# Sweep 2 of a three-sweep graph kernel: products by halves of the array's rows, and a reordered turn between sweeps

### Which function is being tuned?

```python
T0 = x; T1 = adj @ x
T2 = 2 * (adj @ T1) - T0
T3 = 2 * (adj @ T2) - T1
out = T0 @ w[0] + T1 @ w[1] + T2 @ w[2] + T3 @ w[3] + bias
y = layernorm(x + out)
result = layernorm(y + 1.0 - 0.1 * y - 0.01 * sum(y * (adj @ y), axis=1))
```

### What was edited?

In sweep 2 each product of 128 rows becomes two products of 64 rows: rows 0 to 63 of the array into the bank `acc`, rows 64 to 127 into the bank `side` (`multiply_by_rows`). A row of sweep 2 is then gathered from both banks: ScalarE copies `acc` and VectorE adds `side` over 128 x 512 (`gather_rows`).

The second uses of the diagonals of rows 12 and 13 leave sweep 1 and stand in the turn, around those of rows 15 and 14; what rows 14 and 12 gain is turned in the second row of sweep 2 and added there. The last row of sweep 1 takes its diagonal block first. The yield of row 12 stands in another buffer (`sq[:, 1]`), and GpSimd copies the stage values of rows 12 and 13 to `raw`. The bare products that fill waits change in number (10 + 10 + 24 before, 8 + 8 after, and 32 new ones ahead of the first pair of sweep 3).

```diff
@@ -35,6 +35,8 @@
 
+AGAINS = 13, 15, 14, 12
+
 ALONE = 10, 11
@@ -213,11 +215,13 @@
         row = Row(DOWN, r, items, rows[-1] if rows else None, turn_at=turn_at, post_at=turn_at, again_at=turn_at + 1)
-        if 0 < r < nb - 1:
+        if r - 1 in AGAINS:
+            row.again_at = 2 * nb
+        elif r > 0:
             row.carry_at = turn_at + 3
         rows.append(row)
 
-    rows[-1].again_at = nb + 1
+    rows[-1].items.insert(0, rows[-1].items.pop())
     return rows
...
@@ -409,14 +413,15 @@
         row.yielded = n_read + 1
-        row.sums = numbered(bool(row.items) and row.sweep != UP2, 2 if row.carried else 1)
+        row.sums = numbered(bool(row.items), 2 if row.carried else 1)
         if row.carried:
             row.carried.again_turn, row.carried.finished = row.sums.turn, n_read
         if row is p.down[-1]:
-            row.again_turn, row.finished = len(p.taken), n_read + 1
-            row.before.again_turn, row.before.finished = len(p.taken), n_read + 2
-            p.taken.append(n_read + 2)
-            n_read += 2
+            for two in ((15, 13), (14, 12)):
+                for k, r in enumerate(two):
+                    p.down[r].again_turn, p.down[r].finished = len(p.taken), n_read + 1 + k
+                n_read += 2
+                p.taken.append(n_read)
     p.down3[-1].again_turn = len(p.taken)
...
@@ -557,6 +563,10 @@
             return max(b.number for b in p.opening if (b.r == r if c is None else b.c == c)) + 1
+
+        def yield_of(r):
+
+            return sq[:, 1] if r == nb - 4 else h[:, r % 2]
 
@@ -617,6 +627,12 @@
 
+            def gather_side(row):
+
+                act.wait_ge(s_plain, row.diagonal.number + 1)
+                act.wait_ge(*place_free(row.sums.turn))
+                act.activation(turn_in[low, row.sums.place, :], side[high, side_of(row), :], ACT.Copy).then_inc(s_turn_a, 1)
+
             def gather_again(row, part=high):
@@ -681,12 +697,14 @@
                 row_steps(row)
-            gather(p.down[-1])
-            gather_again(p.down[-2], low)
+            gather_side(p.down[15])
+            gather_again(p.down[13], low)
             for g in range(2):
                 round_half(p.up[0].items[0], g)
-            gather_again(p.down[-1])
+            gather_again(p.down[15])
+            gather_again(p.down[14])
             round_v1(nb - 1)
+            gather_again(p.down[12], low)
             for row in p.up[1:]:
@@ -727,14 +745,18 @@
                     pool.wait_ge(s_taken, p.down[r - 1].yielded)
-                    nc.gpsimd.tensor_copy(operand[:, r - 1, :, 0, 1, :], h[:, (r - 1) % 2]).then_inc(s_v2_high, 1)
+                    nc.gpsimd.tensor_copy(operand[:, r - 1, :, 0, 1, :], yield_of(r - 1)).then_inc(s_v2_high, 1)
                     pool.wait_ge(s_v2_high, r)
-                    nc.gpsimd.tensor_tensor(operand[:, r - 1, :, 1, 1, :], h[:, (r - 1) % 2], operand[:, r - 1, :, 0, 1, :],
+                    nc.gpsimd.tensor_tensor(operand[:, r - 1, :, 1, 1, :], yield_of(r - 1), operand[:, r - 1, :, 0, 1, :],
                                             ALU.subtract).then_inc(s_v2, 1)
+                if r - 1 in (12, 13):
+                    nc.gpsimd.tensor_copy(raw[:, r - 1], stage[:, (r - 1) % 2, :, 0]).then_inc(s_p1, 1)
                 if r < nb:
                     pool.wait_ge(s_x_act, nb + r + 1)
                     pool.wait_ge(s_x_dve, nb + r + 1)
-                    if r >= 2:
+                    if r - 2 in (12, 13):
+                        pool.wait_ge(s_p1, r - 13)
+                    elif r >= 2:
                         pool.wait_ge(s_taken, p.down[r - 2].finished)
...
@@ -772,6 +794,20 @@
             up_started = set()
+
+            def multiply_by_rows(b, t, n, first):
+
+
+                place = (b.r + 1) % 2
+                at = slice(t % half * wide, (t % half + 1) * wide)
+                rows = ((low, acc), (high, side))
+                for k, rest in ((0, False), (0, True), (1, False)):
+                    for part, bank in rows:
+                        a = a_low[part, b.slot, t * wide:(t + 1) * wide] if rest else a_high[part, n % HALVES, at]
+                        last = nc.tensor.matmul(bank[:, place, :], operand[part, b.c, t, k].rearrange("p s f -> p (s f)"), a,
+                                                start=first and t == 0 and k == 0 and not rest, stop=False,
+                                                skip_group_check=True)
+                return last
 
@@ -790,6 +826,9 @@
                     for t in range(g * half, (g + 1) * half):
+                        if row.sweep == UP2:
+                            last = multiply_by_rows(b, t, n, first)
+                            continue
                         part = slice((t - g * half) * wide, (t - g * half + 1) * wide)
@@ -892,9 +931,9 @@
 
-            def turn_again(row):
-
-                pe.wait_ge(s_again_in, row.agains)
+            def turn_again(row, other=None):
+
+                pe.wait_ge(s_again_in, max(row.agains, other.agains if other else 0))
                 transpose(row.again_turn)
@@ -905,7 +944,7 @@
                     once(s_y, "y", row.r + 1)
-                source = h[:, row.r % 2] if row.sweep == DOWN else raw[:, row.r]
+                source = yield_of(row.r) if row.sweep == DOWN else raw[:, row.r]
                 multiply_plain(source, row.diagonal, bank_of(row.sweep, row.r)[high], side[low, side_of(row), :], False, True
@@ -933,6 +972,8 @@
                     if done and k == row.turn_at:
+                        if done is p.up[0]:
+                            turn_again(p.down[14], p.down[12])
                         turn(done)
@@ -940,7 +981,7 @@
             pe.wait_ge(s_ready, 1)
-            idle(50)
+            idle(50, acc[:, 0])
             for row in p.down:
@@ -948,13 +989,16 @@
                 row_steps(row, p.down[row.r - 2] if 2 <= row.r < nb - 2 else None, opens=row.r < nb - 2)
-            idle(10)
-            turn(p.down[-1])
-            for row in p.down[-2:]:
-                again(row)
-            idle(10)
-            turn_again(p.down[-1])
-            idle(24)
+            again(p.down[13])
+            turn(p.down[15])
+            pe.wait_ge(s_again_in, p.down[13].agains)
+            idle(8, acc[:, 1])
+            again(p.down[15])
+            again(p.down[14])
+            turn_again(p.down[15], p.down[13])
+            pe.wait_ge(s_again_a, p.down[14].agains)
+            again(p.down[12])
+            idle(8, acc[:, 1])
             for row in p.up:
@@ -969,6 +1013,7 @@
             turn(p.open_rows[1])
+            idle(32, spare[:, 0])
             multiply_pair(p.pairs[0])
@@ -1009,8 +1054,18 @@
                 dve.wait_ge(s_turn_a, row.sums.gathered)
-                nc.vector.tensor_tensor(turn_in[low, place, :], turn_in[low, place, :], side[high, side_of(row), :],
-                                        ALU.add).then_inc(s_turn_d, 1)
+                late = side[high, side_of(row), :]
+                if row is p.down[-1]:
+                    dve.wait_ge(*ended(row))
+                    late = bank_of(row.sweep, row.r)[low]
+                nc.vector.tensor_tensor(turn_in[low, place, :], turn_in[low, place, :], late, ALU.add).then_inc(s_turn_d, 1)
+
+            def gather_rows(row):
+
+                place = row.sums.place
+                dve.wait_ge(s_turn_a, row.sums.gathered)
+                nc.vector.tensor_tensor(turn_in[:, place, :], turn_in[:, place, :], side[:, row.place, :], ALU.add
+                                        ).then_inc(s_turn_d, 1)
 
@@ -1056,9 +1111,9 @@
                     if r >= 2:
-                        dve.wait_ge(s_again, r - 1)
+                        dve.wait_ge(s_again, p.down[r - 2 if r < nb - 2 else r - 4 if r == nb - 2 else 13].agains)
                         dve.wait_ge(s_v2, r - 1)
-                    nc.vector.tensor_tensor(h[:, r % 2], stage[:, r % 2, :, 1], turned[:, bank, :, 0:feat], ALU.add
+                    nc.vector.tensor_tensor(yield_of(r), stage[:, r % 2, :, 1], turned[:, bank, :, 0:feat], ALU.add
                                             ).then_inc(s_taken, 1)
@@ -1088,7 +1143,11 @@
                     dve.wait_ge(s_x_operand, 2 * min(r + 1, nb - 1))
-                    nc.vector.tensor_tensor(raw[:, r], stage[:, r % 2, :, 0], gained, ALU.add).then_inc(s_taken, 1)
+                    p1 = stage[:, r % 2, :, 0]
+                    if r in (12, 13):
+                        dve.wait_ge(s_p1, r - 11)
+                        p1 = raw[:, r]
+                    nc.vector.tensor_tensor(raw[:, r], p1, gained, ALU.add).then_inc(s_taken, 1)
                 else:
@@ -1146,12 +1205,19 @@
                         split_half(b, 0)
-                    if done and done.sweep != UP2 and k == row.turn_at:
+                    if done and k == row.turn_at:
                         dve.drain()
-                        gather(done)
+                        if done.sweep == UP2:
```

(27 more changed lines are left out.)

### What does the profiler show before the change?

The page is one execution under the profiler, slowest core; times in us unless marked ns, Lnnn a source line. Parts: engine busy times, 40 slices in busy tenths (PEclk is TensorE's granted clock), DMA queues, the critical chain, the costliest instruction groups (busy, mean ns, idle before and its releaser), DMA issues.

```text
span 1668.9 us, 18511 instructions
## 1 busy us (share of the span) xinstructions
PE 1627.5 (98%) x7372; PEld 1037.5 (62%) x7372; DVE 1070.7 (64%) x1142; ACT 821.0 (49%) x879; POOL 127.4 (8%) x133
## 2 busy tenths in 40 slices
PE   8999999999999999999999999999999999999986
PEld 4444455565766777688888886556555665676432
DVE  1123334455767788788988987866666766667257
ACT  1112233444656666677777775544444554565111
POOL 0100000001011112000000000210001001000000
PEclk8999999999999999999999999999999999999999
DMA  9999999999999999899999996999999999999997
GB/s 394 415 417 427 426 429 426 428 428 426 428 428 428 420 404 362 312 359 373 371 379 374 377 379 262 412 398 413 405 421 421 421 420 422 421 421 422 421 420 304
DMA packets 75877, 668.26 MB, mean 400 GB/s; under 512 B 8464, under 2 KB 10640, under 8 KB 10896
## 3 DMA queue, kind: packets, MB, share of 16 engines
q1 hardware_dynamic: 73456, 664.96, 97.7%
q10 hardware_dynamic: 2336, 2.13, 0.4%
HBM read 664.96 MB, written 2.10 MB: 400 GB/s over the span
## 4 chain that ended last, share of the span: by engine, by line
PE 89%; DMA 9%; DVE 1%; ACT 1%; issue 0%; SPq 0%; DVEq 0%; ACTq 0%
PE acc L796 19%; PE acc L798 18%; PE acc L800 18%; PE acc L812 14%; DMA a_ring<-a_blocks 9%; PE spare L825 6%; PE side L825 3%; PE side L812 2%; PE spare L923 2%; PE turned L869 1%; PE spare L796 1%; PE spare L798 1%; PE spare L800 1%; PE turned L825 1%; PE spare L812 1%; DVE a_low L1005 1%
## 5 line engine op out<-in xcount | busy, mean ns | idle before, releaser
L1005 DVE TENSOR_TENSOR a_low<-a_ring,a_high 128x1024 fp32r<-128x1024 f32 x718 | 878.7, 1253 | 238.8 <-ACT a_high L610 225.0
L610 ACT ACTIVATE a_high<-a_ring 128x1024 fp32r<-128x1024 f32 x718 | 743.6, 1057 | 350.4 <-PE acc L800 229.0
L796 PE MATMUL acc<-a_high,operand 128*128 128x512 f32 x1320 | 526.4, 399 | 6.9 <-DVE a_low L1005 6.6
L798 PE MATMUL acc<-a_low,operand 128*128 128x512 f32 x1320 | 516.6, 391 | 0.0
L800 PE MATMUL acc<-a_high,operand 128*128 128x512 f32 x1320 | 515.8, 391 | 0.0
L812 PE MATMUL acc<-a_ring,raw 128*64 128x512 f32 x676 | 307.8, 603 | 4.1 <-DMA a_ring<-a_blocks 4.1
L812 PE MATMUL side<-a_ring,raw 128*64 128x512 f32 x656 | 305.8, 603 | 0.0
L796 PEld LDWEIGHTS acc<-a_high,operand 128*128 128x128 f32 x1320 | 248.9, 189 | 90.9 <-DVE a_low L1005 21.4
L800 PEld LDWEIGHTS acc<-a_high,operand 128*128 128x128 f32 x1320 | 249.0, 189 | 53.9
L798 PEld LDWEIGHTS acc<-a_low,operand 128*128 128x128 f32 x1320 | 249.1, 189 | 49.3
L812 PEld LDWEIGHTS acc<-a_ring,raw 128*64 128x64 f32 x676 | 85.0, 137 | 152.2 <-issue 145.9
(11 more groups left out here) (89 smaller groups left out, 797.9 us busy)
## 6 DMA issues: line engine op xcount, KB each, us to landing
a_ring<-a_blocks SPq DMA_DIRECT2D x379, 1024.0 KB, 10.1
a_ring<-a_blocks SPq DMA_DIRECT2D x126, 2048.0 KB, 17.5
a_ring<-x_halves SPq DMA_DIRECT2D x2, 1024.0 KB, 13.2
out<-total ACTq DMA_DIRECT2D x7, 256.0 KB, 9.5
a_ring<-a_blocks SPq DMA_DIRECT2D x2, 512.0 KB, 16.8
out<-total ACTq DMA_DIRECT2D x2, 128.0 KB, 1.7
sq<-weights SPq DMA_DIRECT2D x2, 64.0 KB, 3.0
bias_all<-bias ACTq DMA_DIRECT2D x1, 32.0 KB, 3.3
```

Source lines behind the costliest of these rows:

```text
L610: act.activation(a_high[:, n % HALVES, :], a_ring[:, b.slot, part], ACT.Copy).then_inc(s_high, 1)
L796: nc.tensor.matmul(bank, rounded, a_high[:, n % HALVES, part], start=first and t == 0, stop=False, skip_group_check=True)
L798: nc.tensor.matmul(bank, rounded, a_low[:, b.slot, t * wide:(t + 1) * wide], start=False, stop=False, skip_group_check=True)
L1005: nc.vector.tensor_tensor(a_low[:, b.slot, part], a_ring[:, b.slot, part], a_high[:, n % HALVES, :], ALU.subtract).then_inc(s_low, 1)
```

### How long did it take before?

| what | before |
|---|---|
| time, median of 3 | 1668.56 us (1668.16 to 1670.29) |
| profiled execution | 1670.65 us, span 1668.9 us, mean granted clock 0.993 |
| TensorE busy | 1627.5 us (98%) |
| VectorE busy | 1070.7 us (64%) |
| ScalarE busy | 821.0 us (49%) |
| DMA | 668.26 MB, mean 400 GB/s; 425 to 428 GB/s from 200 to 560 us |
| last product of sweep 1 with new data starts | 670.5 us |
| first product of sweep 2 starts | 681.12 us |
| last product of sweep 2 | just before 1019.9 us |
| VectorE, addition of two 64x512 halves (`turn_in<-turn_in,side`) | x30, mean 690 ns |
| VectorE, 128x256 additions of `post` | mean 416 ns |
| ScalarE, copy of 128x512 out of PSUM | mean 598 ns |

### What did the forecast say?

The prediction took TensorE to set sweep 2's pace, with VectorE almost as slow. From 1668.6 us it took 11 for sweep 2 and 3 for the turn, added 2: 1656.6; it predicted 1656 us, 1649 to 1667 in 8 of 10 cases.

### What happened to the run time?

The edit hardly moved the run time (+0.33%).

The changed kernel takes 1674.85 us (median of 8, 1672.39 to 1675.82), the kernel before 1668.57 us (median of 8, 1668.15 to 1670.29). The ratio is 1.0033, 95% interval 1.0023 to 1.0042: slower by about a third of a per cent, where 0.7% faster was forecast. The profiled execution took 1674.48 us, span 1672.4 us, mean granted clock 0.994. Of all the executions behind this document one was slow, 2886.07 us at a granted clock of 0.681, of the kernel with the last row's addition moved ahead, and it is left out.

A forecast was written before the change was run, and what follows sets the result against it.

The forecast's parts named there:

- What bounds sweep 2: Sweep 2: TensorE sets the pace, busy for all 60 us from 820 to 880 us; transfers wait for slots it frees.
- The halves run together: Sweep 2 products: the two half-height products run side by side in two banks, as the fp32 column halves do.
- The way named for the other side: Sweep 2: row halves go serially or weight loads alternate; at 0.24 us a pair about 1686 us; slower given 0.12.
- The gap between products is hidden, 16 us less on TensorE, 11 of them kept: Sweep 2: hiding 11 ns for each of 12 products in 120 blocks saves TensorE 16 us; 11 us taken.
- The analogy: Sweep 2's row halves likened to paired fp32 column-half products, which start a new pair every 0.43 us without a gap.
- VectorE almost as slow as TensorE, 5 us of the gain lost to it: Sweep 2: VectorE's subtractions and additions, with a new one of about 0.7 us, need 324 us; gain 11 us, not 16.
- The turn, 3 us less and 2 us more in the rows behind it: Turn: two second uses move into TensorE's idle and filler time, 3 us less; sweep 2's first short rows 2 us more.
- the second term: First short rows of sweep 2: longer chain to the next operand, from new addition and late second uses, 2 us more.

### Why was the prediction wrong?

The change made the kernel 0.33% slower (1674.85 us against 1668.57, ratio 1.0033, interval 1.0023 to 1.0042), where 1656 us was forecast. The main cause: cutting the products of sweep 2 into two halves of the array's rows saved next to nothing, because a pair of halves takes as long as the whole product (0.227 us from start to start), and it costs on its own 6 us (1675.24 us against 1669.19, ratio 1.0042): 0.33 us at each of the 14 turns of a row, where full-height transposes stand between half-height products, and 1.8 us of waiting for the addition of the two halves behind the last row. The new turn on its own saves 1.6 us (1667.57 us against 1669.19, ratio 0.9991), and the two ratios add up to that of the whole change.

- **What bounds sweep 2: right.** TensorE was said to set the pace there, the transfers to follow. Work added to TensorE did lengthen the kernel in each experiment that added some (12.1 us for half-height fillers, 14.4 us for products of 256 columns). No run made its work in the sweep shorter.
- **The halves run together: right.** Both halves of a product start within 0.01 us. The way named for the other side, that they would go one after the other or each pair cost more than 0.226 us, did not come about; the loss came between the rows and not within them.
- **The gap between products is hidden, 16 us less on TensorE, 11 of them kept: this step failed.** The gap was read rightly: a full-height product starts every 0.227 us where its 512 columns take 0.213. The forecast took from the fp32 pairs on two column halves, one every 0.43 us, that two halves side by side have no gap. On the row halves a pair starts every 0.227 us, the same. Both halves start together and end together, so both stand through the gap at once, and neither fills that of the other. With the halves as the only change, all distances between products of the sweep, turns left out, add up to 330.2 us against 330.5: 0.3 us saved, and not 16. The analogy compared two things that differ in more than the halves: the fp32 pairs have another type and 64 columns of weights. Products of 256 columns in the kernel before started every 120 ns, again 13 ns over their columns, which is what a fixed extra for each product gives, though a limit by weight loads was not ruled out. That pairs hide the gap did not follow from the fp32 pairs, as full-height bf16 products with no other half beside them have only 3 ns of it: the fillers ahead of sweep 2 start about 0.056 us apart, where their 128 columns at 2.4 GHz take 0.053 us. So the type matters; why fp32r products have the 13 ns is open.
- **What the halves cost was not in the sum.** At each turn of a row the full-height transposes stand between half-height products. In the kernel before, the load for the transposes ran beside the last product; with halves it starts only 0.32 us after that product started, and the load of the next half-height product is as little beside the transposes. That is 0.33 us a turn, 4.55 us for the 14 turns of the sweep with the halves alone (the sweep as a whole took 4.3 us more). A control shows that it is the height: one full-height filler behind each of 116 blocks made a block 3.11 us long, two half-height fillers 2.86. The Trainium skill, "TensorEngine Tiling (Array Packing)", Key Properties, states that a change of the tiling mode drains the TensorE, and the control agrees with a cost at each change of height. Had this term alone been in the forecast's sum, it would still have come out below the kernel before (11 us less against some 5 more): the sign hangs on the saving that did not come.
- **VectorE almost as slow as TensorE, 5 us of the gain lost to it: did not matter.** Its new addition took 0.69 us, as forecast, and TensorE waited 0.4 us for it and the subtractions between 690 and 1010 us. But there was one place that the forecast did not look at: behind the last row the addition stood after a subtraction that itself waited for ScalarE, and TensorE waited 1.8 us. With the two exchanged that wait was gone and the ratio to the kernel before fell from 1.0033 to 1.0013, about 3 us with an uncertainty of about 2.
- **The turn, 3 us less and 2 us more in the rows behind it: right in direction, the second term too large.** In the changed kernel sweep 2 starts 2.8 us earlier (678.33 us against 681.12). With the new turn alone it starts 4.3 us earlier and then takes 1.0 us longer (339.68 us against 338.71). In the time of that kernel 1.6 us less was measured, with an interval from 0 to 3.2, where 1 us less was forecast.

So 4.3 us for the halves within the sweep and 1.8 us of waiting, less 1.6 us for the turn, are 4.5 us. The medians differ by 6.3 us, and their ratio allows 3.8 to 7.0 us. What lies between is no more than the run-to-run difference of the kernel before (medians of 1668.57, 1669.19 and 1670.0 us in three groups of runs), and it was not followed further.

### What carries over to other kernels?

That two products run at the same time on two parts of the array does not say that they fill each other's gaps: if they start and end together, they share the gap, and only the distance between starts, in the case's own shape and type, tells. Count the places where part-height and full-height instructions follow each other before cutting products by rows; here each there-and-back cost 0.20 to 0.33 us. And an addition that the next transposes wait for belongs ahead of work that itself waits for another engine.

### What did the runs show of the hardware?

- A full-height fp32r product with 512 columns starts every 0.227 us at the full clock, 13 ns over its columns; two half-height ones as a pair the same; one with 256 columns every 0.120 us, also 13 ns over. The Trainium skill, "TensorE: Matmul & The Clock Gate", Back-to-back issue gap, gives N / 2.4 + 2.5 ns at the full clock for one isolated product. The bf16 fillers here, 128 columns every 0.056 us, agree with it; the fp32r products show five times the 2.5 ns, and the measurement decides for them.
- Weight loads for the two halves of the rows start within 0.01 us of each other and run beside the products of their own height, also in the same rows (the loads at 813.61 us beside the pair that started at 813.61 us). They do not run beside products of the other height: the load side stood idle for 0.35 us ahead of the transposes and for 0.17 us behind them. There and back cost 0.33 us around the four transposes, and 0.25 us around a full-height filler against two half-height ones.
